# First product cut into eight pieces behind the bank pairs, its copy moved ahead of the next pair, record fetches of SyncE ahead of the edge loads

**Profile.** How to read it: one execution, slowest core, us unless ns; L and a number is a source line. 1 busy time by engine, 2 the same in 40 slices (tenths; PEclk the granted TensorE clock), 3 DMA queues, 4 the chain that set the end, 5 groups by cost and what they waited for, 6 DMA issues and landing times.

```text
span 1006.7 us, 19894 instructions
## 1 busy us (share of the span) xinstructions
PE 856.5 (85%) x8512; PEld 575.3 (57%) x8513; DVE 466.0 (46%) x729; ACT 316.6 (31%) x682; POOL 22.8 (2%) x41
## 2 busy tenths in 40 slices
PE   0354989989679889889978999977999997799997
PEld 0244878888678788864434444434444543344453
DVE  6589998998399888603541021134011116200010
ACT  3773555555345545522321111122111112300000
POOL 3400000000000000000000000000000000000000
PEclk9995999999989999989979999997999998799999
DMA  6553889998869889985003533430635019068761
GB/s 172 187 114 82 243 253 281 297 278 268 226 192 293 249 278 259 293 305 212 1 1 124 219 115 115 137 114 1 225 119 179 1 69 389 1 261 335 320 244 49
DMA packets 164616, 188.82 MB, mean 188 GB/s; under 512 B 128133, under 2 KB 138853, under 8 KB 155550
## 3 DMA queue, kind: packets, MB, share of 16 engines
q1 hardware_dynamic: 154772, 160.38, 48.9%
q10 hardware_dynamic: 8602, 22.96, 6.2%
q0 software_dynamic: 1136, 4.02, 1.3%
HBM read 122.52 MB, written 64.83 MB: 186 GB/s over the span
## 4 chain that ended last, share of the span: by engine, by line
PE 75%; DVE 9%; ACT 6%; issue 3%; DMA 3%; POOL 2%; ACTq 1%; SPq 1%; DVEq 0%; POOLq 0%
PE psum L1278 21%; PE psum L1361 13%; PE psum L1194 10%; PE psum L1153 6%; PE psum L1169 4%; PE psum L1301 3%; PE psum L1302 3%; ACT area L623 3%; PE psum L1154 2%; PE psum L1155 2%; PE psum L1291 2%; PE psum L1293 2%; PE psum L1292 2%; POOL area L534 2%; PE psum L1305 2%
## 5 line engine op out<-in xcount | busy, mean ns | idle before, releaser
L1278 PE MATMUL psum<-area,hp 128*128 128x450 f16 x1050 | 210.3, 360 | 5.3 <-DVE hp L1075 5.3
L1153 PE MATMUL psum<-area 128*128 128x150 bf16 x1050 | 166.1, 236 | 35.1 <-DVE area L875 25.9
L1278 PEld LDWEIGHTS psum<-area,hp 128*128 128x128 bf16 x1050 | 102.3, 98 | 113.6 <-issue 12.8
L1155 PE MATMUL psum<-area 128*128 128x75 bf16 x1050 | 160.3, 199 | 2.0 <-issue 2.0
L1154 PE MATMUL psum<-area 128*128 128x75 bf16 x1050 | 160.9, 202 | 0.0
L875 DVE TENSOR_TENSOR area<-area 128x2280 bf16<-128x2280 bf16 x105 | 140.8, 1341 | 0.0
L1361 PE MATMUL psum<-area,firstAgg 128*128 128x450 f32 x350 | 135.4, 547 | 6.2 <-ACT firstAgg L585 6.2
L621 ACT ACTIVATE area<-psum 128x450 f16<-128x450 f32 x175 | 97.1, 555 | 121.3 <-PE psum L1155 121.2
L1194 PE MATMUL psum<-area,hp 128*128 128x180 f16 (+1 forms) x1350 | 119.5, 238 | 15.2 <-ACT firstAgg L641 15.2
L1153 PEld LDWEIGHTS psum<-area 128*128 128x128 bf16 x1050 | 103.1, 98 | 45.6 <-issue 18.2
L1194 PEld LDWEIGHTS psum<-area,hp 128*128 128x128 bf16 x1350 | 101.1, 96 | 17.1 <-ACT area L623 15.5
(11 more groups left out here) (183 smaller groups left out, 724.8 us busy)
## 6 DMA issues: line engine op xcount, KB each, us to landing
w_dram<-area SPq DMA_DIRECT2D x35, 1125.0 KB, 6.2
area<-c_dram SPq DMA_DIRECT2D x14, 2812.5 KB, 10.0
area<-w_dram SPq DMA_DIRECT2D x7, 5625.0 KB, 16.3
x_all<-in_edge_attr SPq DMA_DIRECT2D x105, 288.0 KB, 4.2
c_dram<-area ACTq DMA_DIRECT2D x35, 562.5 KB, 6.0
rec_dram<-area SPq DMA_DIRECT2D x1, 2240.0 KB, 8.0
out<-x_all SPq DMA_DIRECT2D x6, 256.0 KB
area<-in_dst SPq DMA_DIRECT2D x2, 384.0 KB
```

Source lines behind the costliest of these rows:

```text
L1153: nc.tensor.matmul(ps, lo, K[:, 0:2, :], start=True, stop=False)
L1155: last = nc.tensor.matmul(ps[:, 1, :], lo, K[:, 3, :], start=False, stop=True)
L1278: last = nc.tensor.matmul(psP[J % 2][:, 0:HALF], hp[q][:, s, :], strmC[n % 3][:, :, s, :], start=s == 0 and q == 0, stop=s == HI - 1 and q ...
```

**Old kernel.**

| | us |
|---|---|
| median of 3 runs | 1010.84 |
| lowest, highest | 1006.04, 1015.94 |
| profiled execution, its time | 1008.59 |
| its span | 1006.7 |
| TensorE matmul busy over the span | 856.5 (85%) |
| VectorE busy | 466.0 (46%) |
| ScalarE busy | 316.6 (31%) |
| the stage of the change, about | 80 to 440 |

**Task.**

```python
# layer 0: three rounds
for k in range(3):
    x = concat([h[dst], h[src], e, cond])            # 128 + 128 + 64 + 2 columns
    msg = x @ U_W[k].T + U_b[k]
    agg = segment_sum(msg, dst, num_segments=3125)
    h = gru_cell(agg, h, Wih[k], Whh[k], bih[k], bhh[k])
# layer 1
w = norm * exp(-(relu(lam) + 1e-4) * dt)
h_new = segment_sum(h[src] * w[:, None], dst, num_segments=3125)
```

```python
h = relu(layernorm(x)); x = x + layer0(h, ...)
h = relu(layernorm(x)); x = x + layer1(h, ...)
```

**Modification.**

- TensorE: the first product of two blocks is done in eight pieces of three or four source tiles. They stand behind pairs 0, 1, 3 and 4 (six windows each) of each of two blocks. Behind pair 2 stand the edge sums; the turn of the sums stands behind pair 4 and its piece. The order of the windows is the same.
- ScalarE: the copy of a finished first product stands ahead of the copies of the first pair of a block, no longer behind them.
- SyncE: the fetch of the records of further edges stands ahead of the wait for the edge sums and ahead of the loads of edge features that follow it, no longer behind them.

```diff
--- before.py
+++ after.py
@@ -56,11 +56,13 @@
 
 TP = 96
 
+
 PB = 2
 NPROD = -(-NBLK // PB)
-CUTS = (0, 4, 8, 12, 17, 21, 25)
+SLOT = 2
+CUTS = (0, 3, 6, 6, 9, 12, 15, 18, 18, 21, 25)
 EPS = 1e-5
-assert XG * XR * XJ == E and EPB * SD == BD and CUTS[-1] == HI and len(CUTS) == PB * BBAT + 1
+assert XG * XR * XJ == E and EPB * SD == BD and CUTS[-1] == HI and len(CUTS) == PB * BPAIR + 1
 
 
 def build(nc, x, src, dst, edge_attr, dt_in, norm_in, cond, U_W, U_b, Wih, Whh, bih, bhh, lam, out):
@@ -430,15 +432,14 @@
             load_sums(0, EPB)
             load_sums(EPB, ERING)
             for b in range(NBLK):
+                if b == 1:
+                    sp.wait_ge(tables_ready, 1)
                 if b >= 1:
+                    further_edges(b - 1)
                     sp.wait_ge(e_used, b)
                     j = (b - 1) * EPB + ERING
                     if j < NSUP:
                         load_sums(j, min(j + EPB, NSUP))
-                if b == 1:
-                    sp.wait_ge(tables_ready, 1)
-                if b >= 1:
-                    further_edges(b - 1)
                     store_w(b - 1)
             further_edges(NBLK - 1)
             store_w(NBLK - 1)
@@ -656,12 +657,12 @@
                               ).then_inc(c_stored[b % CRING], 16)
 
             for b in range(NBLK):
+                if b >= 2 * PB + 1 and (b - 2 * PB - 1) % PB == 0:
+                    first_copy((b - 2 * PB - 1) // PB)
                 for n in range(BPAIR):
                     pair_out(b, n)
                     if n == 0 and b >= 2:
                         sum_turned(b - 2)
-                    if n == 0 and b >= 2 * PB + 1 and (b - 2 * PB - 1) % PB == 0:
-                        first_copy((b - 2 * PB - 1) // PB)
                     if n == 1 and b >= 2:
                         store_c(b - 2)
                     if n == 2 and b >= 1:
@@ -1183,6 +1184,8 @@
 
             def first_product(u, s0, s1):
                 b0, b1 = u * PB, min((u + 1) * PB, NBLK)
+                if s0 == s1:
+                    return
                 if s0 == 0:
                     pe.wait_ge(win_out, b1 * BPAIR)
                     pe.wait_ge(turn_ready, b1)
@@ -1232,18 +1235,17 @@
                                 last.then_inc(ex_done, 1)
 
             for b in range(NBLK):
-                for i in range(BBAT):
-                    n = b * BBAT + i
-                    for w in range(n * EB, (n + 1) * EB):
+                for n in range(BPAIR):
+                    for w in range(b * BW + n * PAIR, b * BW + (n + 1) * PAIR):
                         window(w)
                     if b > PB:
-                        u, part = (b - PB - 1) // PB, (b - PB - 1) % PB * BBAT + i
+                        u, part = (b - PB - 1) // PB, (b - PB - 1) % PB * BPAIR + n
                         first_product(u, CUTS[part], CUTS[part + 1])
-                    if b == 0 and i == 1:
+                    if b == 0 and n == 2:
                         turn_stretches()
-                    if i == 1 and b >= 1:
+                    if n == SLOT and b >= 1:
                         sums(b - 1)
-                    if i == 2 and b >= 1:
+                    if n == BPAIR - 1 and b >= 1:
                         turn_sums(b - 1)
                 if b == 1:
                     pe.wait_ge(tables_ready, 1)
```

**Predicted.** The prediction took TensorE, idle only where ScalarE had not freed a bank, to bound the building stage, with DMA limiting the gain. 17 us of gaps plus 6 for the fetch, about 23: 1010.8 - 23 = 988 us, range 978 to 1001.

**After the run.** The edit saved 2.7% of the run time.

The kernel after takes 983.65 us in the median of four runs (981.73 to 987.88), against 1009.51 us (1006.04 to 1015.94) for the kernel before: a ratio of 0.9732 (95% interval 0.9697 to 0.9766). The profiled execution has a span of 980.6 us where it had 1006.7 us.

The account below looks back on a forecast made before the run.

Parts of the forecast that it names:

- The main cause: Building stage: TensorE sets the pace, idle only where ScalarE has not freed a bank; most of both gaps close, 17 us.
- The size of the gaps: TensorE in the building stage: 1.4 us for banks plus 2.8 us for the product's copy in six blocks, some 22 us over 32.
- DMA held the gain down: Building stage: DMA, busy 0.95 to 0.98 at 278 to 290 GB/s, limits the gain; 8.7 us blocks would ask some 8% more.
- the 5 of the sum: Building stage: the 5 us taken off the 22 us of gaps for DMA.
- the 17 us of the sum: Building stage: the part of the 22 us of TensorE gaps that the prediction counted as gain.
- The fetch: Further edges' record, awaited once (VectorE 14.2 us, TensorE 7.3 us): fetched earlier, it lands before TensorE comes, saving about 6 us.
- The way to the other side: Building stage: DMA already the limit, closed gaps return as edge-load waits, switches add 4 us: 1015 us; chance of slower 0.04.
- The switches: TensorE, between windows and product: some 0.1 us for each further piece, 4 us in all.

**Why the prediction was right on the whole and wrong in three of its sizes.**

**The main cause.** The prediction said that TensorE sets the pace of the building stage and idles only where ScalarE has not yet freed a bank, and that pieces behind each pair of banks with the copy moved ahead would close these gaps. That holds. With pieces and copy alone (fetch as before) the kernel takes 0.978 of the time before (0.9747 to 0.9812), 22 of the 27 us of the whole change. Two blocks without a late transfer take 16.87 us where they took 18.79 us, and between 130 and 170 us TensorE is busy 39.19 of 40 us where it was 36.44.

**Both halves of it are needed for the whole gain.** The product's copy alone, moved ahead with the six old pieces, took 1.10 us from a pair of blocks (14.3 us in the whole time); TensorE then still waited 34 times for banks because ten windows in a row outrun the copies. The pieces with the copy back behind the first pair (and the fetch moved) took away the wait for banks, but TensorE came to the next product after six windows instead of ten and waited 1.5 us for the copy instead of 0.94: a pair of blocks took 18.53 us, only 0.26 us less than before. Together they took 1.92 us, more than the 1.36 us of the two added. The whole times do not show this surplus: 14.3 us for the copy alone and 13.7 us (ratio 0.9864, 0.9811 to 0.9917) for pieces and fetch without it add up to 28 us, against 27 us for all three. Their intervals are 4 to 5 us wide to either side, so in the whole time the surplus stays open.

**The size of the gaps was read too low.** The prediction took the idle time in the list of groups, 4.2 us in six blocks (0.7 us a block, 22 us in the stage), as all that could be had. The blocks became 0.96 us shorter each where no transfer was late, (18.79 - 16.87) / 2, which is 31 us over 32 blocks. That list shows the idle time only where one modelled matmul ends before the next begins. The windows' matmuls are 195 to 231 ns long each in the rows, and in the timeline thirty of them in a row start within 1.37 us, some 47 ns apart. So they overlap, and the first part of every delay only uses up the overlap and counts as busy. The timeline of the kernel before shows it at a wait for the product's copy and at one for a bank (start us, us; in brackets the idle time counted):

```profile
184.74 0.20 PE L1155 MATMUL psum<-area 128*128 128x75 bf16 x1
185.88 1.09 PE L1194 MATMUL psum<-area,hp 128*128 128x180 f16 x12 [0.94 <-ACT firstAgg L641]
...
187.88 0.20 PE L1155 MATMUL psum<-area 128*128 128x75 bf16 x1
188.31 0.24 PE L1153 MATMUL psum<-area 128*128 128x150 bf16 x1 [0.24 <-ACT area L623]
```

From start to start these are 1.14 and 0.43 us. Without a wait the same steps take 0.03 to 0.04 us, so the waits cost 1.10 and 0.40 us and are listed as 0.94 and 0.24. Two blocks hold one of the first and two of the second: 1.90 us, of the 1.92 us that went away, and moving the copy alone took exactly the 1.10 us. The Trainium skill says the same of the trace ("Perfetto Trace Analysis", the section on the tensor engine instruction: the end of a TensorE instruction is estimated from its size and is a model, not a measurement). By that rule the idle sums are no exact measure, and the trace agrees: here they are 0.16 us short at every wait. The distance from one block's start to the next has no such fault.

**DMA held the gain down, as said, and by more.** The prediction took 5 us off for DMA, which was busy 0.95 to 0.98 in full stretches. These were its fullest stretches; the others had 0.85 to 0.95. After the change the share is 0.94 to 1.01, the blocks vary between 8.3 and 10.3 us without a pattern, and 30 blocks take 12.5 us above their undisturbed time, where the kernel before had 6.7 us. With five of nine row groups of each edge load left out, the kernel after took 0.959 of the time before, 14 us less than with full loads, and its share was 0.70; the kernel before, treated alike, took 0.9924, 7.7 us less. So about half of this cost is new and half was there before: measured with light loads the same change is worth 0.959 / 0.9924 = 0.966, 34 us, and with full loads 27 us. The two errors, 9 us too few of gaps and about 4 us too few given back (31 - 22, against the 5 of the sum), left the 17 us of the sum at 22 us measured. They partly cancel, so that the forecast came within 5 us is in part luck.

What sets the undisturbed pace now is not settled. With light loads TensorE is busy 39.7 and VectorE 39.5 of 40 us between 130 and 170 us, so both are nearly full, and no run made one of them faster alone.

In the edge loads the packets are rows of 64 numbers, 256 bytes, and the page of the profile counts 128,133 of 164,616 packets under 512 bytes. The Trainium skill ("DMA: Bandwidth & Descriptors", the table at its head) asks for at least 512 bytes a transfer for full rate. No run here changed the packets' size with the bytes kept, so whether it is the packets or the bytes that fill the queues stays open; leaving rows out cuts both.

**The fetch did less than it could.** The prediction wanted the record in before TensorE came there, for 6 us. It came late: TensorE still waited 3.2 us (7.3 before), and the stalled block got 3.9 us shorter (21.75 to 17.85 us). With the fetch alone put back, this kernel lost 4.9 us by the ratios, whose intervals overlap, and its stalled block 5.3 us in the trace. The step that failed is where SyncE would stand. Its queue works in order, and the fetch, moved to the head of a block's work, now comes behind the whole of the previous block's: the wait for TensorE's edge sums, three edge loads, the store of W. The edge sums in question end at 246.9 us, and the loads, the store and the fetch follow (issues on SyncE's queue, start us, us):

```profile
248.92 2.58 SPq L388 DMA_DIRECT2D x_all<-in_edge_attr  x3
251.59 1.05 SPq L411 DMA_DIRECT2D w_dram<-area  x1
257.93 0.35 SPq L406 DMA_DIRECT2D xs<-rec_dram  x1
```

So the fetch is issued 11.0 us behind the edge sums that SyncE waited for, while VectorE wants the record from 252.3 us on. (In the kernel before it came 6.7 us behind the edge sums of one block later.) Between the store and the fetch it still reads the registers that say where to fetch. The chain of waits of the kernel after (start us, us, what; its first line is the later part of the store's issue) shows it:

```profile
252.23 0.41 SPq L411
...
253.54 0.86 SPq L399
...
254.92 0.86 SPq L401
...
256.18 0.89 SPq L402
...
257.93 2.48 DMA xs<-rec_dram
```

and the kernel before, with the fetch behind the edge loads:

```profile
270.81 0.28 SPq L397
...
271.60 0.28 SPq L399
...
272.27 0.27 SPq L400
...
273.41 1.56 DMA xs<-rec_dram
```

From the start of the store's issue to that of the fetch pass 6.3 us, 2.6 us of them in three register reads of 0.86 to 0.89 us, where the same three took 0.27 or 0.28 us each before. VectorE stood still through all of it (8.2 us, once), and the 3.7 us that TensorE waits behind the stall for the next batch's one-hots did not change (3.69 us in both traces). Behind the stall the granted clock is 0.50, the lower level of 1.2 GHz, and a window takes 0.26 us where it takes 0.14 at 1.00. TensorE works at this pace for some 4.7 us in the kernel after and 2.7 us in the kernel before. At half speed that costs half of these times, so by estimate the clock took back about 1 us of what the fetch gave.

**The way to the other side** was that DMA is already the limit and each closed gap returns as a wait for edge loads, with 4 us on top for more switches between windows and product, for a kernel slower than before. The first half exists but is small: one wait of 3.4 us for an edge load in the last block and 5 to 6 us more of scattered delays. The switches did not show: in the kernel before a product's first matmul starts 0.03 us after the last of a window, and a window's first 0.08 us after the last of a product, which is the distance between two matmuls of the product.

**What to carry to other kernels.**

Where an engine fills banks that another empties, put other work of known length behind every bank it fills, not behind a burst of them, and put the copy that frees the long-lived bank ahead of the short-lived ones. Look for what each does to the other's wait. Size such gaps by the distance from block to block in the trace, since idle time in a list of matmuls that overlap is too low, and ask what the faster period asks of DMA: where its share went from 0.85 to 0.98 up to 0.94 to 1.01, a part of the gain came back as delays (here 9 of 31 us). A fetch moved earlier is only as early as the waits and register reads ahead of it on its own queue.

**What the runs showed of the hardware.**

Register reads on SyncE's queue, three ahead of the fetch, depend on where they stand. Behind the issue of the 1,125 KB store of W they took 0.86 to 0.89 us each in the kernel after, 0.86 to 0.91 us in it with the product's copy put back, 0.74 to 1.00 us with the fetch moved alone, and still 0.69 to 0.87 us with the lighter edge loads and a DMA share of 0.70. Behind the edge loads they took 0.27 to 0.29 us in four kernels: before, before with lighter loads, before with the copy moved alone, and after with the fetch put back. That the store in flight slows them fits all eight, but no run moved the store alone. The read between the store and these three, of two registers, took 0.48 us in both orders. The three together cost the fetch 1.5 to 1.9 us of its lead.

Issuing the store of W took SyncE 0.84 to 1.21 us in the kernel after between 130 and 240 us, where most issues of before show 0.35 us, and 0.45 us in most with lighter edge loads. A full set of DMA engines is not enough to make this: in these stretches the kernel after with the fetch put back has a share of 0.94 to 1.00, and half of its stores take 0.35 us, the others 0.43 to 1.85; the kernel before with the fetch moved alone has 0.88 to 0.93, much as before, and 0.86 to 2.3 us in every store. The order on the queue goes with it: the long issues stand right behind the issues of three edge loads, the short ones behind the reads for the further edges. How long they get then depends on what DMA has to do, as the lighter loads show.

Gaps of 0.5 to 1.2 us on TensorE that end in "issue", some in the middle of a product or of a group of windows, are 5.0 us of the kernel after between 176 and 352 us. With lighter edge loads the windows and products between 137 and 187 us have none; what exactly they wait for is not settled.
